# Zero-padded operands for the matmuls of a two-layer cross-attention kernel that use part of the TensorE array

## What was changed

Every matmul and transpose that used 32 rows, or 24 or 32 columns, for its remainder of 160 channels or its 24 maxima now takes operands of 128 rows or columns, with zeros beyond the old ones. The tiles get zero tails (set by seven small or medium VectorE memsets at the start), the weight arrays get zero rows in DRAM, and the reads of the maxima and output tiles take what lies behind as well. `times_values` (32 columns), `by_query` (96 rows) and `by_key` (120 rows) stay as they are.

```diff
+        mpart = mpart_wide[:, 0:QT * MR].rearrange("p (t a b c) -> p t a b c", t=QT, a=2, b=PARTS)
+        o_sb = o_wide[:, 0:QT * C].rearrange("p (t g h d) -> p t g h d", t=QT, g=NG, h=HG)
+        y_sb = y_wide[:, 0:QT * C].rearrange("p (t c) -> p t c", t=QT)
...
-        turned_max = by_key_bank[0][0:MR, 0:S // 2].bitcast(BF16)
+        turned_max = by_key_bank[0][:, 0:S // 2].bitcast(BF16)
...
+                if first:
+                    sp.wait_ge(x_zeroed, LAYERS)
                 sp.dma_start(x_slot[slot][:, 0, :], xT[b, 0:P, :]).then_inc(x_in[slot].sem, 16)
...
-                const(wq_sb[0:CT, layer, 1, :], wq[layer, P:C, :])
+                const(wq_sb[:, layer, 1, :], wq[layer, P:2 * P, :])
...
-                    mm = pe.matmul(o[:, m, :], wq_sb[0:CT, 0, 1, m * P:(m + 1) * P], x_sb[0:CT, 1, :],
+                    mm = pe.matmul(o[:, m, :], wq_sb[:, 0, 1, m * P:(m + 1) * P], x_sb[:, 1, :],
...
-                    mm = pe.matmul(o[:, t * T:(t + 1) * T], qt32[0:CT, 1, t * P:(t + 1) * P],
-                                   kt32[0:CT, 1, :], start=False, stop=True)
+                    mm = pe.matmul(o[:, t * T:(t + 1) * T], qt32[:, 1, t * P:(t + 1) * P],
+                                   kt32[:, 1, :], start=False, stop=True)
...
-                    mm = pe.transpose(turned_max[:, t * P:(t + 1) * P],
-                                      mpart[:, t, :, :, :].rearrange("p a b c -> p (a b c)"), id_b[:, :])
+                    mm = pe.transpose(turned_max[:, t * P:(t + 1) * P], mpart_wide[:, t * MR:t * MR + P], id_b[:, :])
...
-                        mm = pe.transpose(misc[0:c1 - c0, m * S + t * P:m * S + (t + 1) * P],
-                                          o_sb[:, t, :, :, :].rearrange("p g h d -> p (g h d)")[:, c0:c1], id_f[:, :])
+                        mm = pe.transpose(misc[:, m * S + t * P:m * S + (t + 1) * P],
+                                          o_wide[:, t * C + m * P:t * C + (m + 1) * P], id_f[:, :])
...
-                        mm = pe.matmul(misc[:, t * C:(t + 1) * C], oT[0:rows, m, t * P:(t + 1) * P],
-                                       wo_sb[0:rows, layer, m, :], start=(m == 0), stop=(m == 1))
+                        mm = pe.matmul(misc[:, t * C:(t + 1) * C], oT[:, m, t * P:(t + 1) * P],
+                                       wo_sb[:, layer, m, :], start=(m == 0), stop=(m == 1))
...
-                    mm = pe.matmul(o, wq_sb[0:CT, 1, 1, m * P:(m + 1) * P], yT[0:CT, 1, :],
+                    mm = pe.matmul(o, wq_sb[:, 1, 1, m * P:(m + 1) * P], yT[:, 1, :],
...
-                copy("k32", kt32[0:CT, 1, :], bank_of("krem")[0:CT, 0:T])
+                copy("k32", kt32[:, 1, :], bank_of("krem")[:, 0:T])
...
-                act.activation(mrow[:, :], turned_max, ACT.Copy).then_inc(m_row_out.sem, 1)
+                act.activation(mrow[:, :], turned_max[0:MR, :], ACT.Copy).then_inc(m_row_out.sem, 1)
...
+            for slot in x_slot:
+                dve.memset(slot[:, 1, :], 0.0).then_inc(x_zeroed, 1)
...
+            dve.memset(oT[:, 1, :], 0.0).then_inc(tails_zeroed, 1)
+            dve.memset(o_wide[:, QT * C:], 0.0).then_inc(tails_zeroed, 1)
+            dve.memset(y_wide[:, QT * C:], 0.0).then_inc(tails_zeroed, 1)
+            dve.memset(mpart_wide[:, QT * MR:], 0.0).then_inc(tails_zeroed, 1)
```

More of the change, by code:

```diff
@@ L124, in build @@
         mres = sb("mres", [P, QT, 2, HG])
-        mpart = sb("mpart", [P, QT, 2, PARTS, HG], BF16)
+        mpart_wide = sb("mpart", [P, MR + P], BF16)
         mrow = sb("mrow", [MR, S], BF16)
@@ L128, in build @@
         weighed = sb("weighed", [P, QT * HG, 2, D])
-        o_sb = sb("o_sb", [P, QT, NG, HG, D])
+        o_wide = sb("o_sb", [P, QT * C + P - CT])
         oT = sb("oT", [P, 2, S])
@@ L133, in build @@
         res = sb("res", [P, QT, C])
-        y_sb = sb("y_sb", [P, QT, C])
+        y_wide = sb("y_sb", [P, QT * C + P - CT])
         q_parts = sb("q_parts", [P, PARTS, 2 * S], BF16)
         q_rest = sb("q_rest", [P, 2 * S])
+        mpart = mpart_wide[:, 0:QT * MR].rearrange("p (t a b c) -> p t a b c", t=QT, a=2, b=PARTS)
+        o_sb = o_wide[:, 0:QT * C].rearrange("p (t g h d) -> p t g h d", t=QT, g=NG, h=HG)
+        y_sb = y_wide[:, 0:QT * C].rearrange("p (t c) -> p t c", t=QT)
         UNITS = ["k0", "krem", "q", "k1", "s0", "s1"]
@@ L182, in build @@
         gram_zeroed = sem("gram_zeroed")
+        x_zeroed = sem("x_zeroed")
+        tails_zeroed = sem("tails_zeroed")
         pool_init = sem("pool_init")
@@ L296, in _, with load_batch @@
                 s.start(sp)
-            def load_batch(b, slot):
+            def load_batch(b, slot, first=False):
                 sp.dma_start(ctx_slot[slot][:, 0, :], ctxT[b, 0:P, :]).then_inc(ctx_in[slot].sem, 16)
                 sp.dma_start(ctx_slot[slot][:, 1, :], ctxT[b, P:CD, :]).then_inc(ctx_in[slot].sem, 16)
+                if first:
+                    sp.wait_ge(x_zeroed, LAYERS)
                 sp.dma_start(x_slot[slot][:, 0, :], xT[b, 0:P, :]).then_inc(x_in[slot].sem, 16)
@@ L309, in _ @@
             const(wki, wk_ip.rearrange("(a p) c -> p a c", p=P), keys_in)
-            load_batch(0, 0)
+            load_batch(0, 0, True)
             for layer in range(LAYERS):
                 const(wq_sb[:, layer, 0, :], wq[layer, 0:P, :])
-                const(wq_sb[0:CT, layer, 1, :], wq[layer, P:C, :])
+                const(wq_sb[:, layer, 1, :], wq[layer, P:2 * P, :])
             const(wvt, wv_text.rearrange("(a p) c -> p a c", p=P))
@@ L319, in _ @@
                 const(wo_sb[:, layer, 0, :], wo[layer, 0:P, :])
-                const(wo_sb[0:CT, layer, 1, :], wo[layer, P:C, :])
+                const(wo_sb[:, layer, 1, :], wo[layer, P:2 * P, :])
             const(bo_sb[:, :, :], bo)
@@ L686, in _ @@
             pe.wait_ge(zeroed, 2)
+            pe.wait_ge(tails_zeroed, 4)
             pe.wait_ge(kinds_in, (1 + NG) * 16)
@@ L775, in turn_o @@
                     pe.wait_ge(q1_rest.sem, q1_rest.at(n - 1, 1))
-                for m, (c0, c1) in enumerate(((0, P), (P, C))):
+                for m in range(2):
                     for t in range(QT):
-                        mm = pe.transpose(misc[0:c1 - c0, m * S + t * P:m * S + (t + 1) * P],
-                                          o_sb[:, t, :, :, :].rearrange("p g h d -> p (g h d)")[:, c0:c1], id_f[:, :])
+                        mm = pe.transpose(misc[:, m * S + t * P:m * S + (t + 1) * P],
+                                          o_wide[:, t * C + m * P:t * C + (m + 1) * P], id_f[:, :])
                 mm.then_inc(o_turned.sem, 1)
@@ L785, in project_out @@
                 for t in range(QT):
-                    for m, rows in enumerate((P, CT)):
-                        mm = pe.matmul(misc[:, t * C:(t + 1) * C], oT[0:rows, m, t * P:(t + 1) * P],
-                                       wo_sb[0:rows, layer, m, :], start=(m == 0), stop=(m == 1))
+                    for m in range(2):
+                        mm = pe.matmul(misc[:, t * C:(t + 1) * C], oT[:, m, t * P:(t + 1) * P],
+                                       wo_sb[:, layer, m, :], start=(m == 0), stop=(m == 1))
                 mm.then_inc(y_mm.sem, 1)
@@ L793, in turn_y @@
                 pe.wait_ge(y_ready.sem, y_ready.at(n, 1))
-                for m, (c0, c1) in enumerate(((0, P), (P, C))):
+                for m in range(2):
                     for t in range(QT):
-                        mm = pe.transpose(misc[0:c1 - c0, m * S + t * P:m * S + (t + 1) * P], y_sb[:, t, c0:c1],
-                                          id_f[:, :])
+                        mm = pe.transpose(misc[:, m * S + t * P:m * S + (t + 1) * P],
+                                          y_wide[:, t * C + m * P:t * C + (m + 1) * P], id_f[:, :])
                 mm.then_inc(y_turned.sem, 1)
@@ L1152, in side_by_side @@
         return np.concatenate([w0[:, :P], w1[:, :P], w0[:, P:], w1[:, P:], pad], axis=1)
-    wq = np.zeros((LAYERS, C, 2 * P), f)
-    wq[0, :, :C] = dims_first(L0_xattn_Wq)
-    wq[1, :, :C] = dims_first(np.asarray(L1_xattn_Wq).T)
+    wq = np.zeros((LAYERS, 2 * P, 2 * P), f)
+    wq[0, :C, :C] = dims_first(L0_xattn_Wq)
+    wq[1, :C, :C] = dims_first(np.asarray(L1_xattn_Wq).T)
+    wo = np.zeros((LAYERS, 2 * P, C), f)
+    wo[0, :C] = np.asarray(L0_xattn_Wout)
+    wo[1, :C] = np.asarray(L1_xattn_Wo).T
     kind = np.zeros((2, PARTS, HG, NG, HG, L), f)
@@ L1177 @@
         "wq": wq,
-        "wo": np.stack([np.asarray(L0_xattn_Wout), np.asarray(L1_xattn_Wo).T]),
+        "wo": wo,
         "bo": np.tile(np.stack([np.asarray(L0_xattn_bout), np.asarray(L1_xattn_bo)]), (P, 1, 1)),
```

## What the kernel has to compute

```python
# layer 0, per batch (layer 1: the same without sem and spatial_mask)
q, k, v = x @ Wq, text @ Wk, text @ Wv             # [256,160], [77,160], [77,160]
text_out = softmax(q_h k_h^T * scale) v_h           # per head
sem      = ((softmax(q k^T * scale) @ text) @ ip^T) * scale
ip_out   = softmax(q_h (ip Wk_ip)_h^T * scale + 0.5 * sem) * spatial_mask @ (ip Wv_ip)_h
out      = (text_out + ip_out) @ Wout + bout + x
```

## Where the time went without the edit

| | |
|---|---|
| median of 3 runs | 902.07 us (900.33 to 904.17) |
| profiled execution's own time, its span | 907.03 us, 905.1 us |
| PE busy | 848.8 us, 94% |
| weight loads (PEld) | 419.5 us, 46% |
| DVE, ACT, POOL busy | 70%, 60%, 36% |
| chain that ended last | PE 68%, issue 16%, DMA 7%, POOL 5% |

### One profiled run, no edit

One profiled execution on the slowest core, in us unless ns is written; L12 is line 12 of the kernel. 1 busy time (PEld: TensorE's weight loads), 2 busy tenths in 40 slices (PEclk: granted clock), 3 DMA queues, 4 the chain that ended last, 5 costly groups with the idle time before them and its releaser, 6 DMA issues.

```text
span 905.1 us, 22182 instructions
## 1 busy us (share of the span) xinstructions
PE 848.8 (94%) x6032; PEld 419.5 (46%) x6072; DVE 629.3 (70%) x1579; ACT 544.6 (60%) x1114; POOL 329.2 (36%) x805
## 2 busy tenths in 40 slices
PE   5999999779999988999899999999999999999996
PEld 3666666424454544445354545444434434344342
DVE  4444554568878876787788788767777777777770
ACT  1444443336766655666566666667666676766764
POOL 1333333324445343454435445523222322323221
PEclk9999999869999999999999999999999999999998
DMA  8899999943233423333343323233232222222210
GB/s 231 292 311 293 296 310 341 309 166 103 82 116 93 130 57 101 123 103 102 93 142 92 122 71 87 59 100 104 76 81 70 75 80 64 80 75 70 80 27 25
DMA packets 99194, 118.34 MB, mean 131 GB/s; under 512 B 8477, under 2 KB 79773, under 8 KB 99101
## 3 DMA queue, kind: packets, MB, share of 16 engines
q1 hardware_dynamic: 99124, 117.60, 43.3%
HBM read 61.57 MB, written 52.06 MB: 126 GB/s over the span
## 4 chain that ended last, share of the span: by engine, by line
PE 68%; issue 16%; DMA 7%; POOL 5%; ACT 2%; SPq 1%; DVE 0%; POOLq 0%; ACTq 0%; DVEq 0%
PE by_key L730 18%; PE pv_bank L748 17%; PE by_query L697 14%; PE by_key L735 8%; DMA qs<-mrow 7%; POOL probs L473 5%; PE misc L787 3%; PE pv_bank L758 2%; PE by_key L765 2%; PE misc L806 1%; ACT mrow L940 1%; PE misc L805 1%; PE misc L778 1%; ACT probs L927 1%; PE misc L796 0%
## 5 line engine op out<-in xcount | busy, mean ns | idle before, releaser
L927 ACT ACTIVATE probs<-by_key 128x512 f32<-128x512 f32 x440 | 252.4, 591 | 57.6 <-PE by_key L730 42.2
L730 PE MATMUL by_key<-qs,ks 120*128 120x256 bf16 x1280 | 241.7, 277 | 32.2 <-DMA qs<-mrow 25.6
L697 PE MATMUL by_query<-ks,qs 96*128 96x512 bf16 x640 | 215.6, 389 | 4.4 <-DVE mx L1055 4.4
L748 PE MATMUL pv_bank<-probs,vtile 128*32 128x256 f32 x2560 | 199.4, 391 | 1.0 <-ACT probs L927 0.9
L730 PEld LDWEIGHTS by_key<-qs,ks 120*128 120x128 bf16 x1280 | 96.8, 98 | 206.6 <-issue 51.3
L927 ACT ACTIVATE probs<-probs 128x512 f32<-128x512 f32 x200 | 116.8, 621 | 87.7 <-DVE probs L1084 87.7
L1058 DVE TENSOR_REDUCE mx<-by_query 128x2 f32<-128x870 f32 x160 | 168.7, 1055 | 0.0
L1047 DVE TENSOR_REDUCE mx<-by_query 128x2 f32<-128x154 f32 x320 | 100.7, 315 | 88.0 <-PE by_query L697 84.3
L516 POOL TENSOR_TENSOR weighed<-weighed,mask_sb 128x64 f32<-128x64 f32 x80 | 23.4, 293 | 333.3 <-DVE weighed L1068 333.3
L473 POOL TENSOR_TENSOR probs<-probs 128x512 bf16<-128x512 f32 x48 | 55.5, 1156 | 122.5 <-DVE probs L1017 122.5
L748 PEld LDWEIGHTS pv_bank<-probs,vtile 128*32 128x32 f32 x2560 | 62.1, 108 | 80.3 <-issue 73.8
(11 more groups left out here) (112 smaller groups left out, 1011.6 us busy)
## 6 DMA issues: line engine op xcount, KB each, us to landing
ks<-k_stack SPq DMA_DIRECT2D x80, 288.0 KB
k_stack<-probs SPq DMA_DIRECT2D x48, 384.0 KB, 4.5
qs<-q_stack SPq DMA_DIRECT2D x80, 144.0 KB
sem_k_dram<-probs SPq DMA_DIRECT2D x16, 384.0 KB, 4.2
k_stack<-probs SPq DMA_DIRECT2D x48, 96.0 KB, 3.3
q_stack<-probs SPq DMA_DIRECT2D x24, 192.0 KB, 2.2
q_stack<-q_parts SPq DMA_DIRECT2D x24, 192.0 KB, 2.8
sem_k_dram<-probs SPq DMA_DIRECT2D x8, 512.0 KB, 4.9
```

The source lines that it names most:

```text
L697: mm = pe.matmul(by_query_bank[j % 2][:, t, :], qs[0:MROW, g, j, t * P:(t + 1) * P], ks[0:MROW, g, j, :], start=True, stop=True)
L730: mm = pe.matmul(o[:, c * S:(c + 1) * S], ks[0:KROWS, g, j, k * P:(k + 1) * P], qs[0:KROWS, g, j, :], start=(not here or c == 0), stop=not ...
L748: mm = pe.matmul(pv_bank[VW * j:VW * (j + 1), 0:S], vtile[:, g, c, j, :], probs[:, (HG * g + j) % RING, c * S:(c + 1) * S], start=(c == 0) ...
L927: act.activation(place, src, ACT.Exp, scale=SCALE).then_inc(probs_ready.sem, 1)
```

## A guess before measuring

TensorE was taken to set the pace of both item stages, the DMA that of the preparation. The terms -10 - 5.5 - 5 + 1, near -19 us, with 2 taken off for layer 0, gave 885 us, range 877 to 896.

## Timing with the edit

Run time went down by 2.7%.

The kernel takes 879.14 us (877.16 to 880.18, 4 runs) in place of 902.95 us (900.33 to 904.17, 4 runs): a ratio of 0.9733, 95% interval 0.971 to 0.9755. The profiled execution took 880.18 us, its span 878.2 us. It is not a matter of TensorE's clock: the mean granted clock was 0.976 to 0.980 of full speed in the runs of the changed kernel and 0.980 to 0.987 in 13 of the kernel before.

What follows compares the result with a forecast made beforehand.

Steps and rivals of the forecast that it cites:

- TensorE sets the pace of the item stages: Both item stages: TensorE busy 344.62 of 376 us in layer 0 and 334.83 of 345 us in layer 1.
- Output projections save 0.6 us each, 16 times: Output projections: eight instructions take about 1.2 us in place of 1.76 with loads back to back, 9 to 10 us in all.
- Query projections save 0.7 us each, 8 times: Query projections of 2.41 us: four exposed loads of about 0.17 us less in each of 8 items, 5.5 us.
- The turn of the maxima saves 0.13 us, 40 times, in layer 1: Layer 1, by-key pair to next by-query matmul: 0.4 us at full width in place of 0.53, 5 us in all.
- The same turn loses about 1 us in layer 0: Layer 0, transposes beside 32-column value matmuls: the change of shape only moves, 0 to 0.05 us lost, 40 times.
- 2 us were taken off: Layer 0: the wait for the maxima's row, 25.6 us in all, can grow as matmuls ahead of it shrink; 2 us.
- The preparation gains nothing: Preparation: set by the DMA, busy 0.97 there, so what its query and text matmuls gain should be lost.
- The memsets and larger weights lie in the idle start: Start of the kernel: the memsets and larger weights fall in idle time; no term in the sum.
- The transposes of the output stay as they are: Transposes of the output: unchanged by the padding; no term in the sum.
- the two terms of the maxima together: Turn of the maxima: 5 us saved in layer 1 and about 1 us lost in layer 0.
- The way to a slower kernel that was named: Full-width transposes cost 0.2 us in 80 groups, 16 us; layer 0's 10 us vanish; about 907 us; chance of slower 0.04.

## Review

### Why the prediction was right

The main cause of the shorter time is that TensorE's weight loads run ahead again where the used part of the array used to change. In an output projection of the kernel before, the weight loader stood still for 0.17 us at each of four changes between the 128-row and the 32-row parts; with all 128 rows the eight loads follow without a gap, and the projection takes 1.09 us in place of 1.76. That it is the change, and not the 32 rows, was shown by ordering the same instructions so that two changes were left of four: the output projection took 1.37 us, the query projection 2.01 us in place of 2.41, and the kernel 892.27 us in place of 903.22. With the projections alone widened the kernel took 887.52 us, with the transposes of the maxima alone widened 892.41 us. The whole change takes 879.14 us in place of 902.95.

The Trainium skill, TensorEngine Tiling (Array Packing), Key Properties, says: "Changing tiling mode (not just tile) drains the TensorE". The trace agrees, if 32 rows or 24 columns in use count as such a mode, which no run here shows: a load behind a change did not start with the matmul before it, as the others do, but 0.17 us after the loader was free (0.33 us in the query projections). The page gives no price; the runs give 0.20 us for a change into a pair of these f32 matmuls, and 0.10 us for one into bf16 matmuls.

Point by point:

- *TensorE sets the pace of the item stages.* Right. In layer 1 an item became 37.6 - 35.9 = 1.7 us shorter, and TensorE's own terms give 0.68 + 5 x 0.195 = 1.66.
- *Output projections save 0.6 us each, 16 times.* 0.68 us, since unbroken pairs of 160-column matmuls follow each other at 1.09 / 4 = 0.27 us and not at 0.30: 10.9 us.
- *Query projections save 0.7 us each, 8 times.* 0.69: 5.5 us. The number came out by luck. It took the loader's gap of 0.17 us in an output projection for the price of a change; in the query projection that gap is 0.33 us and the saving is the same. What a change costs is seen at the matmuls: 0.10 us ahead of it and 0.10 us more in an f32 pair behind it. Of the four changes the last leads into bf16 matmuls and costs 0.10 us, so the four make 3 x 0.20 + 0.10 = 0.70 us, near 4 x 0.17.
- *The turn of the maxima saves 0.13 us, 40 times, in layer 1.* It saves 0.19 to 0.20, about 7.8 us. The 0.10 us of gap ahead of the transposes was counted, and the second gap, behind them, was put at 0.03 us where it is 0.09, nearly as large as the first.
- *The same turn loses about 1 us in layer 0.* The sign was wrong. TensorE loses 0.03 us there, as forecast, but the transposes begin 0.10 us sooner (0.64 us behind the first matmul ahead of them in place of 0.74), and in three of five groups the row of maxima that they start is what the group waits for. With the transposes alone widened a layer-0 item without a long wait took 48.7 us in place of 48.9, an estimate of 8 x 0.2 = 1.6 us in all.
- *2 us were taken off, since the wait for that row could grow.* It did not: 20.2 us in place of 25.6. The groups shortened most are those that hold a projection, and those had no wait for the row before or after.
- *The preparation gains nothing.* Nothing could be told apart: with its matmuls alone widened the ratio was 0.998 (0.9957 to 1.0002). The reason given was only half right. TensorE filled 20.0 of 20 us there in the kernel before, so it did set the pace of the early batches; when it became faster the stores of the key parts took over, it stood still for 2.86 and 3.92 us in the late ones, and with these two waits the granted clock fell to half for 3.4 and 6.8 us.
- *The memsets and larger weights lie in the idle start.* Right. The change adds six memsets (the section on the change says seven); the last ends at 10.7 us of the trace, and VectorE then stands idle for 4.9 us. TensorE's first matmul, which waits for a load of the context, starts at 8.74 us in place of 9.15.
- *The transposes of the output stay as they are.* Right. In the kernel before, two transposes of 128 columns and two of 32 took 456.63 - 456.19 = 0.44 us (timeline of PE)

```profile
456.19 0.60 PE L778 MATMUL misc<-id_f,o_sb 128*128 128x128 f32 x4
456.63 0.38 PE L730 MATMUL by_key<-qs,ks 120*128 120x256 bf16 x2
```

  and four of 128 columns in the changed kernel take 0.43 (from 448.64 to 449.07).

The terms add up to 10.9 + 5.5 + 7.8 + 1.6 = 25.8 us; measured are 23.8 us between the medians, or by the ratio 24 (22 to 26). The forecast of 885 us was 6 us too long; the two terms of the maxima together were 5.4 us too small (7.8 + 1.6 against 5 - 1), more than any other. The way to a slower kernel that was named, full-width transposes at 0.2 us more in each of 80 groups, did not come about: in layer 1 the two transposes take 0.12 us of TensorE's time, where the narrow ones with their two gaps took 0.31. (Its sum, with the 10 us of layer 0 lost, would by the forecast's own terms be 902 - 9.5 + 16 = 908.5 us and not 907.)

### What to carry to other kernels

Where full-array matmuls alternate with ones that use a remainder of rows or columns, look at the weight loader's timeline: an idle time of "issue" before each change of shape is the sign. The price is read from the starts of the matmuls, against a stretch of one shape: here 0.20 us for a change into an f32 pair and 0.10 us for one into bf16 matmuls, whether the loader was idle for 0.17 or 0.33 us. Zero padding or grouping the small ones removes it. Padding streams no more columns, and in the projections it cost TensorE nothing, while grouping gave over half of their gain without any zeros (0.39 of 0.68 us). Count how many changes really go away: where small tiles follow anyway, as the value matmuls did behind the maxima in layer 0, widening only moves the change, and what it then does to the next wait decides. And look at what waits next: in the preparation the faster TensorE only ran into the stores, and the granted clock fell with its waits.

### What had not been expected of the hardware

- The price of a change does not follow the loader's idle time: 0.17 us of it beside 160-column matmuls and 0.33 us beside 256-column ones went with 0.68 and 0.69 us for four changes.
- Not every small operand costs a change. The 32-column f32 transposes of the output ran behind 128-column ones without a gap, 0.44 us for four, while the 24-column bf16 transposes of the maxima had a gap of 0.10 us ahead of them and one of 0.09 us behind.
- The Trainium skill, TensorEngine Tiling (Array Packing), Restrictions and Gotchas, lists transposes of FP32 input as incompatible with column tiling. The trace agrees in so far as those transposes behaved like full-width ones; whether they ran in that mode the trace does not show, and no run here changed their type to test it.
- 96 and 120 rows cost no change against 128: in both kernels by-query matmuls (96 rows, 512 columns) and pairs of by-key matmuls (120 rows, 256 columns each) follow each other at 0.22 us, and in the changed kernel the full-width transposes follow them without a gap.
